# One column's row loads placed anew in ScalarE's instruction stream, in a recommendation head

**Profiler page.** One profiled execution on the slowest core, in us unless ns is written; L12 is line 12 of the kernel. 1 busy time (PEld: TensorE's weight loads), 2 busy tenths in 40 slices (PEclk: granted clock), 3 DMA queues, 4 the chain that ended last, 5 costly groups with the idle time before them and its releaser, 6 DMA issues.

```text
span 8575.6 us, 116127 instructions
## 1 busy us (share of the span) xinstructions
PE 4858.3 (57%) x14593; PEld 2639.0 (31%) x14593; DVE 4720.9 (55%) x5654; ACT 1713.5 (20%) x2819; POOL 5934.1 (69%) x6281
## 2 busy tenths in 40 slices
PE   3555555555555555655556555555555555555556
PEld 1333333332333333332333323332333333332333
DVE  4555555555555555555555555555555555555555
ACT  1222112121222212121222112121121212121222
POOL 7777676676766766767667676676766766667664
PEclk8777767776777767776767767776777767776777
DMA  3222222222222222222222222222222222222221
GB/s 90 57 57 53 52 53 52 52 53 53 54 51 53 53 53 52 53 53 53 53 52 53 53 53 52 52 53 53 53 52 53 53 52 53 52 53 53 53 52 32
DMA packets 347760, 456.71 MB, mean 53 GB/s; under 512 B 189323, under 2 KB 243478, under 8 KB 346934
## 3 DMA queue, kind: packets, MB, share of 16 engines
q0 software_dynamic: 200768, 411.57, 19.5%
q1 hardware_dynamic: 111056, 22.89, 1.5%
q10 hardware_dynamic: 35110, 15.44, 0.8%
HBM read 449.28 MB, written 0.07 MB: 52 GB/s over the span
## 4 chain that ended last, share of the span: by engine, by line
ACTq 28%; PE 27%; DVE 22%; issue 17%; ACT 5%; POOL 1%; DVEq 0%; DMA 0%; SPq 0%; POOLq 0%
ACTq L436 24%; PE ps_h L781 18%; DVE ps_gs L677 6%; DVE mix L670 6%; ACTq L427 3%; PE ps_gs L818 2%; ACT L465 2%; PE ps_hp L832 1%; DVE g L689 1%; DVE pairT L720 1%; ACT gT L507 1%; PE ps_hp L740 1%; PE ps_gs L825 1%; PE ps_cate L761 1%; POOL rows L390 1%
## 5 line engine op out<-in xcount | busy, mean ns | idle before, releaser
L390 POOL DMA_INDIRECT rows<-in_item_emb,ids_use x6274 | 5933.3, 946 | 2547.5 <-issue 1878.3
L781 PE MATMUL ps_h<-w_sb,pairT 128*128 128x512 f32 x3840 | 2105.4, 694 | 7.2
L740 PE MATMUL ps_hp<-gnn_sb,xT 128*128 128x128 f32 x1280 | 459.2, 459 | 1696.7 <-ACT xT L494 1625.9
L616 DVE TENSOR_REDUCE rows<-rows 128x128 f32<-128x5376 f32 x128 | 1175.8, 9186 | 23.7 <-DMA rows<-in_item_emb,ids_use 23.7
L781 PE MATMUL ps_h<-w_sb,gT 128*128 128x512 f32 x1536 | 1054.9, 826 | 113.7 <-ACT gT L507 113.7
L781 PEld LDWEIGHTS ps_h<-w_sb,pairT 128*128 128x128 f32 x3840 | 806.9, 225 | 1006.1 <-issue 893.0
L644 DVE COPY scores<-ps_hp 128x40 f32<-128x40 f32 x128 | 25.5, 199 | 1829.5 <-PE ps_hp L742 1800.0
L677 DVE TENSOR_REDUCE ps_gs<-mix 128x768 f32<-128x4608 f32 x128 | 1028.7, 8037 | 4.4
L740 PEld LDWEIGHTS ps_hp<-gnn_sb,xT 128*128 128x128 f32 x1280 | 308.8, 297 | 1761.2 <-ACT xT L494 1663.5
L494 ACT COPY xT<-ps_x 128x128 f32<-128x128 f32 x128 | 33.9, 265 | 2721.1 <-issue 2697.2
L818 PE MATMUL ps_gs<-ident,g 128*128 128x128 f32 x768 | 195.1, 426 | 649.2 <-DVE g L689 649.2
(11 more groups left out here) (109 smaller groups left out, 5049.5 us busy)
## 6 DMA issues: line engine op xcount, KB each, us to landing
mix<-in_item_emb SPq DMA_DIRECT2D x16384, 0.5 KB
rows<-in_item_emb ACTq DMA_DIRECT2D x14112, 0.5 KB
rows<-in_item_emb,ids_use POOLq DMA_INDIRECT x6274
rows<-in_item_emb SPq DMA_DIRECT2D x2016, 0.5 KB
mm_sb<-in_item_mm SPq DMA_DIRECT2D x128, 64.0 KB
w_sb<-in_mlp_w ACTq DMA_DIRECT2D x1, 5376.0 KB, 28.0
ids_raw<-in_ids SPq DMA_DIRECT2D x128, 25.5 KB
row_no<-in_ids SPq DMA_DIRECT2D x128, 1.0 KB
```

Of the source, the lines that this page charges most:

```text
L390: return nc.gpsimd.indirect_dma_start(out=dst, out_offset=None, in_=item_emb, in_offset=bass.IndirectOffsetOnAxis(ap=ids_use[:, j, column: ...
L616: nc.vector.tensor_reduce(rows[:, j, L, :], rows[:, j, 0:FIRST_ROWS, :].rearrange("p l d -> p d l"), AX.X, ALU.add).then_inc(rows_a_summed, 1)
L740: nc.tensor.matmul(ps_hp[:, m * D:(m + 1) * D], xT[:, m, :], gnn_sb[:].rearrange("p h o -> p (h o)"), start=True, stop=True)
L781: return nc.tensor.matmul(ps_h1[:], lhsT, w1_sb[:, k, :], start=False, stop=stop)
```

**Starting point.**

- median of three runs: 8576.72 us (8575.03 to 8577.76)
- the profiled execution: time, span: 8577.88 us, 8575.6 us
- busy: POOL, PE, DVE, ACT: 5934.1, 4858.3, 4720.9, 1713.5 us
- chain that ended last: ACT's queue (ACTq), PE, DVE, issue, ACT: 28%, 27%, 22%, 17%, 5%
- POOL's gathers: count, busy, idle before them, of which "issue": 6274, 5933.3, 2547.5, 1878.3 us
- granted TensorE clock, mean: 0.716

**Task.**

```python
like_feat, view_feat, id_feat = cate_emb[likes], cate_emb[views], item_emb[item_id]
y = layernorm(item_mm @ mm_w + mm_b) * ln_g + ln_b
img_feat = gelu(y)
hist_feat = (item_emb[item_seq] * mask).sum(1) / clip(mask.sum(1), 1)   # 50 rows of 128 floats per item
x = stack([0, like_feat, view_feat, id_feat, img_feat, hist_feat])
hp = einsum('bni,hio->bnho', x, gnn_W)
att = softmax(leaky_relu(ei + ej))              # 4 heads over 6 nodes
g = elu(att @ hp + x);  s = g * gate(g)
p = [ (s[:, i] @ bi_W[i]) * s[:, j]  for i < j ]     # 15 pairs
out = sigmoid(mlp(concat([g, p])))              # 2688 -> 512 -> 256 -> 1
```

**Change tried.** The 112 single-row DMAs of ACT, and the register loads of their offsets, stand at other places of its stream. The batches are now of 32, 32, 16 and 32 rows (before: 32, 32, 32 and 16). In order of the stream, in a tile, the DMAs behind each instruction are:

| behind | before | after |
|---|---|---|
| copy of the history transpose | 0 | load of 32 offsets, 2 |
| attention Exp | load of 16 offsets, 9 | 13 |
| Gelu of layer 1 / copy of h1T / Gelu of layer 2 | 0 / 7 / 0 | 3 / 6 / 6 |
| second Exp of the ELU | 0 | 2, then wait for `ids_ready`, load of 32 offsets |
| Exp of the gate | wait for `ids_ready`, load of 32 offsets, 28 | 32, load of 32 offsets |
| copy of mmT | 4, load of 32 offsets | 14 |
| copies of the categories | 0 | 4 |
| Sqrt / image Gelu | 4 / 0 | 3 / 1 |
| copy of the id and image transposes | 28, load of 32 offsets, 32 | 10, load of 16 offsets, 16 |

```diff
-    ACT_BATCHES = [(0, 32), (32, 64), (64, 96), (96, P - SP_ROWS)]
+    ACT_BATCHES = [(0, 32), (32, 64), (64, P - SP_ROWS - 32), (P - SP_ROWS - 32, P - SP_ROWS)]
...
                 n = value(act, SLOTS * i + j + 1)
-                if rows_of is not None:
-                    act.wait_ge(ids_ready, value(act, SLOTS * rows_of[0] + rows_of[1] + 1))
-                    act.sem_inc(act_rows_begun, 1)
-                    to = rows_of[1]
-                    offsets = load_offsets(to, 0)
-                    load_rows(to, 0, offsets, 0, 28)
+                if to is not None:
+                    load_rows(to, 0, offsets, 0, 32)
+                    offsets = load_offsets(to, 1)
                 act.wait_ge(mmT_ready, n)
                 nc.scalar.copy(mmT[:], ps_x[:, 0:P]).then_inc(mmT_copied, 1)
-                if rows_of is not None:
-                    load_rows(to, 0, offsets, 28, 32)
-                    offsets = load_offsets(to, 1)
+                if to is not None:
+                    load_rows(to, 1, offsets, 0, 14)
...
                                ).then_inc(idimgT_copied, 1)
                 bring_table(ACT.Exp)
-                if rows_of is not None:
-                    load_rows(to, 1, offsets, 4, 32)
+                if to is not None:
+                    load_rows(to, 1, offsets, 22, 32)
                     offsets = load_offsets(to, 2)
-                    load_rows(to, 2, offsets, 0, 32)
+                    load_rows(to, 2, offsets, 0, ACT_BATCHES[2][1] - ACT_BATCHES[2][0])
...
                 nc.scalar.copy(xT[:, 4, :], ps_x[:, 0:P]).then_inc(histT_copied, 1)
+                offsets = None
+                if next_rows is not None:
+                    offsets = load_offsets(next_rows, 3)
+                    load_rows(next_rows, 3, offsets, 0, 2)
...
                 nc.scalar.activation(elu_e[:], elu_e[:], ACT.Exp, scale=-1.0).then_inc(elu_exp_ready, 1)
+                if next_rows is not None:
+                    load_rows(next_rows, 3, offsets, 30, 32)
+                if not last:
+                    act.wait_ge(ids_ready, value(act, SLOTS * (i + 1) + j + 1))
+                    act.sem_inc(act_rows_begun, 1)
+                    offsets = load_offsets(j, 0)
```

More of the change, by code:

```diff
@@ L437, in load_rows, with early @@
                                   ).then_inc(act_rows_landed[j][q], 16)
-            def early(i, j, rows_of=None):
+            def early(i, j, to=None, offsets=None):
                 n = value(act, SLOTS * i + j + 1)
-                if rows_of is not None:
-                    act.wait_ge(ids_ready, value(act, SLOTS * rows_of[0] + rows_of[1] + 1))
-                    act.sem_inc(act_rows_begun, 1)
-                    to = rows_of[1]
-                    offsets = load_offsets(to, 0)
-                    load_rows(to, 0, offsets, 0, 28)
+                if to is not None:
+                    load_rows(to, 0, offsets, 0, 32)
+                    offsets = load_offsets(to, 1)
                 act.wait_ge(mmT_ready, n)
                 nc.scalar.copy(mmT[:], ps_x[:, 0:P]).then_inc(mmT_copied, 1)
-                if rows_of is not None:
-                    load_rows(to, 0, offsets, 28, 32)
-                    offsets = load_offsets(to, 1)
+                if to is not None:
+                    load_rows(to, 1, offsets, 0, 14)
                 act.wait_ge(cate_rows_ready, n)
@@ L458, in early @@
                                ).then_inc(cate_rows_copied, 1)
+                if to is not None:
+                    load_rows(to, 1, offsets, 14, 18)
                 act.wait_ge(meanvar_ready, n)
                 nc.scalar.activation(ln_std[:], ln_mv[:, 1:2], ACT.Sqrt, bias=ln_eps[:, 0:1]).then_inc(std_ready, 1)
-                if rows_of is not None:
-                    load_rows(to, 1, offsets, 0, 4)
+                if to is not None:
+                    load_rows(to, 1, offsets, 18, 21)
                 act.wait_ge(img_pre_ready, n)
                 nc.scalar.activation(mix[:, j, 4, 0, :], img_pre[:], ACT.Gelu).then_inc(img_ready, 1)
+                if to is not None:
+                    load_rows(to, 1, offsets, 21, 22)
                 act.wait_ge(idimgT_ready, n)
@@ L469, in early, with hidden_layers @@
                 bring_table(ACT.Exp)
-                if rows_of is not None:
-                    load_rows(to, 1, offsets, 4, 32)
+                if to is not None:
+                    load_rows(to, 1, offsets, 22, 32)
                     offsets = load_offsets(to, 2)
-                    load_rows(to, 2, offsets, 0, 32)
-            def hidden_layers(i, j, rows_of=None):
+                    load_rows(to, 2, offsets, 0, ACT_BATCHES[2][1] - ACT_BATCHES[2][0])
+            def hidden_layers(i, j, to=None, offsets=None):
                 n = value(act, SLOTS * i + j + 1)
[L478 to L481, removed]
+                if to is not None:
+                    load_rows(to, 3, offsets, 2, 15)
                 act.wait_ge(h1_pre_ready, n)
                 nc.scalar.activation(h1[:], ps_h1[:], ACT.Gelu).then_inc(h1_ready, 1)
+                if to is not None:
+                    load_rows(to, 3, offsets, 15, 18)
                 act.wait_ge(h1T_ready, n)
                 nc.scalar.copy(h1T[:].rearrange("p k s -> p (k s)"), ps_h1[:]).then_inc(h1T_copied, 1)
-                if rows_of is not None:
-                    load_rows(to, q, offsets, 9, ACT_BATCHES[q][1] - ACT_BATCHES[q][0])
+                if to is not None:
+                    load_rows(to, 3, offsets, 18, 24)
                 act.wait_ge(h2_pre_ready, n)
                 nc.scalar.activation(ps_h2, ps_h2, ACT.Gelu).then_inc(h2_ready, 1)
+                if to is not None:
+                    load_rows(to, 3, offsets, 24, 30)
             def tile(i, j, first, last):
                 n = value(act, SLOTS * i + j + 1)
+                next_rows = None if first or (last and j == SLOTS - 1) else 1 - j
                 act.wait_ge(histT_ready, n)
                 nc.scalar.copy(xT[:, 4, :], ps_x[:, 0:P]).then_inc(histT_copied, 1)
+                offsets = None
+                if next_rows is not None:
+                    offsets = load_offsets(next_rows, 3)
+                    load_rows(next_rows, 3, offsets, 0, 2)
                 act.wait_ge(e_shifted, n)
@@ L498, in tile @@
                 if not first:
-                    hidden_layers(*preceding(i, j), None if last and j == SLOTS - 1 else following(i, j))
+                    hidden_layers(*preceding(i, j), next_rows, offsets)
                     bring_table(ACT.Exp)
@@ L510, in tile @@
                 nc.scalar.activation(se_e[:], se_a[:], ACT.Exp, scale=-1.0).then_inc(se_e_ready, 1)
-                if not last or j + 1 < SLOTS:
-                    early(*following(i, j), None if last else (i + 1, j))
+                if not last:
+                    early(*following(i, j), j, offsets)
+                elif j + 1 < SLOTS:
+                    early(*following(i, j))
             early(0, 0)
```

**Estimate beforehand.** The prediction took POOL to become the bound: 8577 us less 669 us of waits for other engines gives 7908 us, plus 63 to 164 us for the loop's turn; it forecast 8010 us, range 7910 to 8130 us.

**After the run.** Faster: a run takes 7.0% less time than it did.

The time is 7980.84 us, median of four runs (7974.84 to 7983.99), beside 8575.88 us before: ratio 0.9305, 95% interval 0.9289 to 0.9321. The profiled execution has a span of 7977.2 us, and the mean granted TensorE clock is 0.748 beside 0.716. PE's busy time is 4886.4 us beside 4858.3, so the gain is not one of faster matmuls.

The account below looks back on a forecast made before the run.

Parts of the forecast that it names:

- The stretch behind the image stage: ACT's stream from the id and image copy to the history copy: about 11 us instead of 22, with 26 DMAs there.
- The chain through ACT, PE and DVE: Work passing between these three engines in each tile: loses about 8 to 9 us of its 67 to 68 us.
- the delays ahead of it: Time given back: about 2 us at the mmT copy, Sqrt and image Gelu, about half a microsecond before the ELU.
- POOL's gathers become the bound: POOL's 49 gathers need 61.2 us a tile by themselves; without waits for other engines POOL's time is 7908 us.
- a loop's turn of 63 to 164 us: Loop's turn on POOL, hidden by waits before: 1 to 2.6 us over 63 turns, added to POOL's time.
- SP's work: SP's issuing of row DMAs, taken as 60.0 us a tile, beside 61.2 us for POOL's gathers.
- the sum: POOL's time without waits, 7908 us, plus 63 to 164 us for the loop's turn; forecast 8010 us.
- The rival: Moved DMAs delay PE's copies 12.6 us a tile, history copy gains only 11: about 8780 us; chance of slower 0.04.

**Why the prediction was right.**

The kernel got faster by 595 us, since 34 of the 60 single-row DMAs that ACT issued between the copy of the id and image transposes and the copy of the history transpose were taken away from there. ACT works through its stream in order, so the history copy stood 14.7 us behind the finished history mean (4061.83 to 4076.56), and PE and DVE waited with it. With the 60 DMAs and their full offset load put back there and the other offset loads left where the change moved them, the kernel took 8577.9 us, the time of before. The gain stopped at 595 us because SP's stream of row DMAs, at 62.0 us a tile, then set the end. The prediction had the cause right and named the wrong engine for this bound; that its 8010 us came within 29 us of the time is luck, as two of its errors nearly cancel (below).

Point by point:

- *The stretch behind the image stage sets the end, and shrinks from 22 to about 11 us.* Right: the last DMA there came about 10 us behind the copy.
- *The chain through ACT, PE and DVE loses 8 to 9 us a tile.* The mechanism was right and the size somewhat small. With the loads of SP and POOL cut so that neither was in the way, the kernel took 7304 us in its one run, 9.9 us a tile under the time before. Averaged over its tiles, the stretch behind the image stage gave back 11.5 us where 11 were expected, and the delays ahead of it, foreseen as some 2.5 us, are 1.3.
- *The kernel can't use all of it; POOL's gathers become the bound, at 7908 us and a loop's turn of 63 to 164 us.* This is the step that failed. There was a floor, but it was SP's. SP's work was read as 60.0 us a tile, from the first to the last DMA of one tile, and set below POOL's 61.2. That stretch leaves out what lies between tiles, 0.4 us in one of the loop's two tiles and 3.0 us in the other, and in the other tile it is itself 60.7 us. After the change SP's tiles start 62.0 us apart, and SP waits for nothing until its last DMA; before, its waits for ids (559 us) hid this. With SP's 16 single-row DMAs of a tile replaced by one, the time fell to 7921.6 us; with 6 of POOL's 49 gathers left out instead, it stayed at 7978.5.
- *The loop's turn on POOL costs 1 to 2.6 us.* It costs nothing that shows. In the kernel where POOL alone set the pace, each gather starts 0.30 to 0.32 us behind the end of the one before, at the start of a tile, with the loop's turn ahead of it or not, as within a tile. Its gathers and their spacing came to 5937.5 + 1914.7 = 7852 us, beside 5933.3 + 1878.3 = 7812 before; most of that is the usual 0.3 us at the 121 starts of a tile that had been waits (37 us). ACT's 2.6 us, which is 2.84 in the rows that it was read from (4073.72 to 4076.56), is found on SP (3.0 against 0.4 us) but not on POOL. So POOL alone sets the end at 7922 us and not at 8010: the 102 us that the sum allowed for the turn were 88 too many, the missing SP term is worth 59 us, and these two errors leave the 29 us by which the sum missed.
- *The rival: the 34 moved DMAs hold up copies that PE needs, and the kernel gets slower.* They cost about 1 us a tile between the gate's copy and the id and image copy (22.2 us before, 23.1 with both loaders lightened) and 0.4 us ahead of the ELU, out of the 12.6 feared. Most of them fell into time in which ACT had waited for PE: the copy of the categories starts 4.95 us behind the copy of mmT with 4 DMAs between them, and 4.67 with 14.

The Trainium skill (DMA: Bandwidth & Descriptors, section "Issuing engines are not separate DMA queues") says that issuing DMAs from several engines only saves the sequencer's time for initiating them, which is usually small relative to the DMA itself. How long one of these DMAs takes from issue to landing, no run here shows. Over a tile it is the sequencer's time that set the end: the DMA engines were 23 to 24% busy and a packet of 512 bytes took 31 ns of one of them, while SP spent some 60 of 62.0 us a tile in issuing, about 0.32 us for each row of 512 bytes, and in loading offsets.

**What to carry to other kernels.**

An engine that issues many small DMAs is an in-order worker, and its compute instructions wait behind them; put the DMAs where that engine waits for others anyway, and count them against the length of that wait. Before forecasting the gain, list every engine's own time a period with all waits taken out, from start of tile to start of tile and with the loop's turn. List the queues that have no busy time in the profile among them. The largest of these times is the new floor. Here 9.9 us a tile came free, and SP's stream let only 4.6 (595 / 128) through.

**What the runs showed of the hardware.**

The turn of the loop costs engines differently: 2.6 us on SP, 2.7 on ACT (after the change its last DMA ends 2.77 us ahead of the history copy behind the turn, at 4026.49, and 0.04 us in the other tile), and nothing that shows on POOL. Two engines issuing single-row DMAs at once hardly slowed each other: after the change SP's item rows start 0.329 us apart on average while ACT issues and 0.323 while it doesn't. And what set the pace changed in mid-execution without any change in the work: after the change SP and POOL both ran with hardly a pause, at 62.0 and 61.3 us a tile. In the first 2 ms the others waited for POOL's rows in nearly every tile; SP fell behind POOL by 0.7 us a tile, and from 3 ms on they waited for SP's rows alone.
